# First normalisation, low-rank and beta products of token groups 1 to 3 made inside the head loop's first three steps

**Trace summary.** The page is one execution under the profiler, slowest core; times in us unless marked ns, Lnnn a source line. Parts: engine busy times, 40 slices in busy tenths (PEclk is TensorE's granted clock), DMA queues, the critical chain, the costliest instruction groups (busy, mean ns, idle before and its releaser), DMA issues. The chain is left out here.

```text
span 2532.0 us, 48447 instructions
## 1 busy us (share of the span) xinstructions
PE 2161.7 (85%) x11776; PEld 1596.5 (63%) x11776; DVE 1852.2 (73%) x4684; ACT 1655.8 (65%) x3946; POOL 1446.0 (57%) x1780
## 2 busy tenths in 40 slices
PE   6788888888888888888888888888888884889999
PEld 4566666666666666666666666666666663455555
DVE  3688888888888888888888888888888885641111
ACT  3777777777777777777777777777777761331111
POOL 3566666666676767676666666666666662210000
PEclk8899999999999999999999999999999995899999
DMA  1000000000000000000000000000000002000000
GB/s 51 1 11 4 11 4 10 4 10 4 10 4 10 4 10 4 10 4 10 4 10 4 10 4 10 4 10 4 10 4 10 4 1 53 1 0 9 8 8 8
DMA packets 46927, 22.38 MB, mean 9 GB/s; under 512 B 18305, under 2 KB 45441, under 8 KB 46721
## 3 DMA queue, kind: packets, MB, share of 16 engines
q1 hardware_dynamic: 46720, 20.55, 3.0%
HBM read 18.44 MB, written 2.10 MB: 8 GB/s over the span
## 5 line engine op out<-in xcount | busy, mean ns | idle before, releaser
L561 DVE SCALAR_TENSOR_TENSOR conv<-pj,taps,conv 128x510 f32<-128x510 f32 (+2 forms) x768 | 577.3, 752 | 79.2 <-ACT conv L756 64.5
L478 POOL TENSOR_TENSOR scan<-halves,scan 128x256 f32<-128x256 f32 x448 | 333.2, 744 | 408.7 <-ACT halves L746 408.6
L955 PE MATMUL xb<-a_lev,lT 128*128 128x128 f32 x1792 | 302.1, 291 | 169.3 <-issue 121.3
L955 PEld LDWEIGHTS xb<-a_lev,lT 128*128 128x128 f32 x1792 | 241.2, 192 | 293.7 <-issue 152.6
L923 PE MATMUL pj<-normT,w_in 128*128 128x512 f32 x768 | 371.9, 607 | 41.3 <-DVE conv L561 39.5
L489 POOL TENSOR_TENSOR a_lev<-a_own,masks 128x768 f32<-128x768 f32 (+1 forms) x128 | 264.7, 2089 | 227.9 <-DVE a_own L703 227.9
L498 POOL TENSOR_TENSOR eP<-eT,halves 128x256 f32<-128x256 f32 x448 | 348.9, 785 | 0.0
L974 PE MATMUL xb<-eP,halves 128*128 128x128 f32 x1792 | 294.4, 287 | 46.1 <-POOL eP L498 27.6
L481 POOL TENSOR_TENSOR scan<-halves 128x256 f32<-128x256 f32 x448 | 311.1, 694 | 0.0
L746 ACT ACTIVATE halves<-scan 128x512 f32<-128x512 f32 x448 | 298.4, 666 | 1.4 <-POOL scan L481 1.4
L598 DVE COPY_PREDICATED mix_own<-masks,xb 128x256 f32<-128x256 uint32 x448 | 271.0, 605 | 24.7 <-PE xb L974 22.5
(11 more groups left out here) (147 smaller groups left out, 4552.5 us busy)
## 6 DMA issues: line engine op xcount, KB each, us to landing
w_in<-in_L_attn_Ww SPq DMA_DIRECT2D x16, 128.0 KB, 2.2
w_in<-in_L_attn_Wk SPq DMA_DIRECT2D x16, 128.0 KB, 2.2
w_in<-in_L_attn_Wq SPq DMA_DIRECT2D x16, 128.0 KB, 2.2
w_in<-in_L_attn_Wv SPq DMA_DIRECT2D x16, 128.0 KB, 2.2
wo_raw<-in_L_attn_Wo SPq DMA_DIRECT2D x16, 128.0 KB, 2.0
out<-resid SPq DMA_DIRECT2D x4, 512.0 KB, 2.9
resid<-in_L_attn_hidden_states SPq DMA_DIRECT2D x1, 1536.0 KB, 8.2
wf<-in_L_attn_Wf SPq DMA_DIRECT2D x16, 64.0 KB, 1.9
```

The source lines that it names most:

```text
L478: pool.tensor_tensor(walk(line, 0, (2 * h, P // h), (TT + h, 2), (1, h)), packed(half(i, k)[:, 0:SEQ], k), walk(line, h, (2 * h, P // h), ...
L561: dve.scalar_tensor_tensor(dst, src, taps[:, n, KW - 1 - back:KW - back], dst, ALU.mult, ALU.add).then_inc(conv_done, 1)
L955: last = pe.matmul(xb[0][:, cols(n)], lT[:, k % 3, n, :], a_lev[:, k, n, :], start=True, stop=True)
```

**Starting point.**

| what | value |
|---|---|
| median of 3 runs (lowest, highest) | 2535.86 us (2532.87, 2536.3) |
| the profiled execution's own time | 2533.48 us |
| its span | 2532.0 us |
| TensorE matmul busy (PE) | 2161.7 us, 85% |
| TensorE weight load busy (PEld) | 1596.5 us, 63% |
| VectorE busy (DVE) | 1852.2 us, 73% |
| ScalarE busy (ACT) | 1655.8 us, 65% |
| GpSimd busy (POOL) | 1446.0 us, 57% |
| mean granted TensorE clock | 0.977 |

**Task.**

```python
h = _layernorm(x)                      # (x - mean) / sqrt(var + 1e-5)
q, k, v, w = [silu(conv(h @ Wn)) for each of Wq, Wk, Wv, Ww]
w = l2norm(w)
g = jax.nn.log_sigmoid(h @ Wf1 @ Wf2)  # f1T holds h @ Wf1, transposed
beta = jax.nn.sigmoid(h @ Wb)
gate = h @ Wg1 @ Wg2 + bg2             # g1T holds h @ Wg1, transposed
o = gsa2_scan(q, k, v, w, g, beta)
x = x + (o * rsqrt(mean(o * o) + EPS) * norm_w * sigmoid(gate)) @ Wo
x = x + ffn(_layernorm(x))
```

**Modification.** The group's chain is cut into pieces: statistics and scaling (VectorE), the power (GpSimd), and per 128 columns the turning (TensorE) and the copy (ScalarE). Group 0 goes through them in front of the loop, with its own low-rank and beta products. Step u of the first three steps does the pieces of group u+1 among the level loop's work (`group_ahead`), all five through the PSUM bank `ob`. Beta is stored raw, and its sigmoid is taken group by group in the step that uses it. The low-rank weights get their own buffers. GpSimd builds the masks in front of the loop after group 0's power alone, and VectorE and ScalarE wait for them inside the loop. The diff, cut to its core:

```diff
@@ -122,66 +122,73 @@
...
+            def vector_stats(self, dve, g, first=None, rest=None):
+                if first is not None:
+                    dve.wait_ge(first if g == 0 else rest, 16)
+                for c in range(NC):
+                    dve.bn_stats(stats[:, c, :], resid[:, bass.ds(g * NC + c, 1), :].rearrange("p a d -> p (a d)")
+                                 ).then_inc(self.stats_ready, 1)
+                for c in range(NC):
+                    at_least(dve, self.stats_ready, g * NC + (c + 1))
+                    dve.sem_inc(self.stats_seen, 1)
+                    dve.bn_aggr(moments[:, c, :], stats[:, c, :]).then_inc(self.moments_ready, 1)
+                at_least(dve, self.moments_ready, g * NC + NC)
+                dve.tensor_scalar(var_eps[:, :], moments[:, :, 1], 1e-5, None, ALU.add
+                                  ).then_inc(self.var_ready, 1)
+
+            def vector_scale(self, dve, g):
+                dve.wait_ge(self.rstd_ready, g + 1)
+                at_least(dve, self.turned, g * KT)
+                for c in range(NC):
+                    dve.tensor_scalar(normed[:, c, :],
+                                      resid[:, bass.ds(g * NC + c, 1), :].rearrange("p a d -> p (a d)"),
+                                      moments[:, c, 0:1], rstd[:, c:c + 1], ALU.subtract, ALU.mult
+                                      ).then_inc(self.normed_ready, 1)
+
...
+            def pool_group(self, pool, g):
+                pool.wait_ge(self.var_ready, g + 1)
+                pool.tensor_tensor(rstd[:, :], var_eps[:, :], minus_half[:, 0:NC], ALU.pow
+                                   ).then_inc(self.rstd_ready, 1)
+
...
+            def turn(self, pe, bank, g, k):
+                at_least(pe, self.normed_ready, g * NC + NC)
+                for c in range(NC):
+                    last = pe.transpose(bank[:, c * P:(c + 1) * P], normed[:, c, k * P:(k + 1) * P], ident[:, :])
+                last.then_inc(self.turned, 1)
+
...
+            def copy_group(self, act, bank, g, k, mirrored=False):
+                at_least(act, self.turned, g * KT + (k + 1))
+                if mirrored:
+
+                    act.activation(normT[:, k, bass.ds(g * TT, SEQ)], backwards(bank[:, 0:SEQ], SEQ), ACT.Copy)
+                    act.activation(normT[:, k, bass.ds(g * TT + SEQ, SEQ)], bank[:, SEQ:TT], ACT.Copy
+                                   ).then_inc(self.norm_done, 1)
+                else:
+                    act.activation(normT[:, k, bass.ds(g * TT, TT)], bank[:, :], ACT.Copy
+                                   ).then_inc(self.norm_done, 1)
+
...
@@ -352,6 +364,10 @@
             return walk(ident[:, :], 0, (0, NC), (1, P))
+
+        def norm_ahead(a):
+
+            return a is not None and isinstance(a.g, int) and a.u < NP - 1
         def run(engine_step):
@@ -371,11 +387,11 @@
                 sp.dma_start(resid[:, NC:, :], x_v[:, NC:, :]).then_inc(x_rest, 16)
-                sp.dma_start(conv[:, 0, 0:HID].rearrange("p (k c) -> p k c", k=KT),
+                sp.dma_start(low_w[:, 0],
                              Wf1.rearrange("(k p) c -> p k c", p=P)).then_inc(const_in, 16)
-                sp.dma_start(conv[:, 1, 0:HID].rearrange("p (k c) -> p k c", k=KT),
+                sp.dma_start(low_w[:, 1],
                              Wg1.rearrange("(k p) c -> p k c", p=P)).then_inc(const_in, 16)
-                sp.dma_start(conv[:, 2, 0:KT * H].rearrange("p (k c) -> p k c", k=KT),
+                sp.dma_start(beta_w[:, :, :],
                              Wb.rearrange("(k p) c -> p k c", p=P)).then_inc(const_in, 16)
@@ -429,12 +445,12 @@
                                    pattern=[[-1, P]], channel_multiplier=1).then_inc(const_ready, 1)
-                norm.pool(pool)
+                norm.pool_group(pool, 0)
                 pool.wait_ge(anti_zero, 1)
                 pool.affine_select(out=anti[:, :], in_=anti[:, :], compare_op=ALU.not_equal, fill=float(P), base=1 - P,
                                    pattern=[[1, P]], channel_multiplier=1).then_inc(masks_ready, 1)
-                same = halves[:, 0, :, 0:P]
+                same = halves[:, 1, :, 0:P]
                 pool.memset(same, 1.0).then_inc(same_ready, 1)
@@ -498,6 +514,8 @@
                                            ).then_inc(ep_done, 1)
+                    if norm_ahead(a):
+                        norm.pool_group(pool, a.u + 1)
                     if b is not None:
@@ -527,6 +545,8 @@
                         at_least(pool, vt_read, a.times(1, -1))
+                        if isinstance(a.g, int):
+                            pool.wait_ge(beta_ready, a.u + 1)
                         bt = beta[:, a.g, a.u * NC:(a.u + 1) * NC] if isinstance(a.g, int) else \
@@ -539,8 +559,8 @@
             def _(dve):
-                norm.vector(dve, x_first, x_rest)
-                dve.wait_ge(masks_ready, 9)
+                norm.vector_stats(dve, 0, x_first, x_rest)
+                norm.vector_scale(dve, 0)
                 dve.wait_ge(const_ready, 1)
@@ -602,6 +622,8 @@
                                             ).then_inc(mix_read, 1)
+                    if norm_ahead(a):
+                        norm.vector_stats(dve, a.u + 1, x_first, x_rest)
                     if b is not None and b.u == 0:
@@ -665,6 +687,8 @@
                             tap_back(a, n, back)
+                        if k == 0 and norm_ahead(a):
+                            norm.vector_scale(dve, a.u + 1)
                     if b is not None:
@@ -693,6 +717,8 @@
                         at_least(dve, scores_ready, a.times(1, -1))
+                        if isinstance(a.g, int) and a.u == 0:
+                            dve.wait_ge(masks_ready, 9)
                         at_least(dve, own_read, a.times(1, 1))
@@ -708,22 +734,23 @@
             def _(act):
-                def low_copies(g):
-                    for n in range(2):
-                        at_least(act, low_full, g * 2 + (n + 1))
-                        if n == 0:
-                            act.activation(f1T[:, bass.ds(g * TT, TT)], xb[0][:, :], ACT.Copy).then_inc(low_read, 1)
-                        else:
-                            act.activation(g1T[:, bass.ds(g * TT, SEQ)], backwards(xb[1][:, 0:SEQ], SEQ), ACT.Copy)
-                            act.activation(g1T[:, bass.ds(g * TT + SEQ, SEQ)], xb[1][:, SEQ:TT], ACT.Copy
-                                           ).then_inc(low_read, 1)
-                norm.scalar(act, [pj[0], pj[1]], low_copies, mirrored=True)
-                act.wait_ge(masks_ready, 9)
-                act.wait_ge(beta_full, 1)
-                act.wait_ge(const_in, 64)
-                act.activation(beta[:, :, :], lb[:, 0:NCH * H].rearrange("p (c h) -> p h c", h=H), ACT.Sigmoid
-                               ).then_inc(low_read, 1)
+                def low_copy(g, n, bank):
+                    act.wait_ge(low_full, 3 * g + n + 1)
+                    if n == 0:
+                        act.activation(f1T[:, cols(g, TT)], bank[:, :], ACT.Copy).then_inc(low_read, 1)
+                    elif n == 1:
+                        act.activation(g1T[:, cols(2 * g, SEQ)], backwards(bank[:, 0:SEQ], SEQ), ACT.Copy)
+                        act.activation(g1T[:, cols(2 * g + 1, SEQ)], bank[:, SEQ:TT], ACT.Copy).then_inc(low_read, 1)
+                    else:
+                        act.activation(beta[:, :, cols(g, NC)], bank[:, 0:NC * H].rearrange("p (c h) -> p h c", h=H),
+                                       ACT.Copy).then_inc(low_read, 1)
+                norm.copy_group(act, pj[0], 0, 0, True)
+                norm.copy_group(act, pj[1], 0, 1, True)
+                low_copy(0, 0, xb[0])
+                low_copy(0, 1, xb[1])
+                low_copy(0, 2, lb)
                 def step(act, a, b, c, d):
@@ -777,6 +804,17 @@
                                        ).then_inc(lev_read, 1)
+                    def group_ahead(k):
+                        if not norm_ahead(a):
+                            return
+                        if k < KT:
+                            norm.copy_group(act, ob, a.u + 1, k, True)
+                        else:
+                            low_copy(a.u + 1, k - KT, ob)
+                    if norm_ahead(a) and a.u == 1:
+                        act.wait_ge(masks_ready, 9)
                     tap(b, V)
@@ -792,6 +830,10 @@
                                        fb[:, :].rearrange("p (s t) -> p s t", s=NS), ACT.Sigmoid).then_inc(f_read, 1)
+                        if isinstance(a.g, int):
+                            act.wait_ge(low_read, 3 * a.u + 3)
+                            act.activation(beta[:, :, cols(a.u, NC)], beta[:, :, cols(a.u, NC)], ACT.Sigmoid
+                                           ).then_inc(beta_ready, 1)
                     turned(0)
@@ -804,10 +846,12 @@
                     turned(2)
+                    group_ahead(0)
                     silu(a, W)
                     keep_half(b, 5)
```

(96 more changed lines are left out.)

**Effect.** Run time went up by 2.8%.

The changed kernel takes 2609.6 us (median of 4 runs, 2602.3 to 2617.45) against 2535.06 us: 1.0285 times the time before, 95% interval 1.0268 to 1.0301. It is slower by 2.9%. The profiled execution took 2608.56 us with a span of 2607.1 us; the mean granted clock fell from 0.977 to 0.963.

What follows compares the result with a forecast made beforehand. One chain of TensorE and ScalarE work was taken to bound the kernel ahead of the head loop. Starting 26.2 us earlier, less 18.5 us given back in three steps, nets 7.7 us: 2528 us against 2535.06, range 2518 to 2536.

Steps and rivals of the forecast that it cites:

- From the fourth step on nothing changes.: Head loop after its first three steps: no change in time, so no term in the sum.
- Ahead of the loop: Only token group 0 stays in front, so the loop's first product starts near 19.2 us, not 45.39: 26.2 us earlier.
- The work given back: First three steps: 7.1 us of TensorE work added to each, costing 7.5, 5.5 and 5.5 us, 18.5 us together.
- TensorE's gaps: Steps 1 and 2: TensorE busy 14.18 us of 20 in one stretch, yet extra pieces cost 5.5 us per step.
- a higher clock: Granted 0.83 from 80 to 100 us; a busier TensorE could keep it higher, shifting the time a few microseconds.
- The net gain: Whole kernel: 26.2 us earlier start less 18.5 us given back in the first three steps, 7.7 us.
- The strongest way to a slower kernel: Alternation through ob drops TensorE's clock to half; 21 us moved work doubles, plus waits: about 2544 us; slower, chance 0.07.

**Why the prediction was wrong.**

The forecast was 2528 us, faster by 0.3%; the kernel took 2609.6 us, slower by 2.9%.

**The step that failed: "From the fourth step on nothing changes."** Its work does not change: the head loop's TensorE code is the same 1558 instructions. Its place does. Work moved from a short loop in front into written-out steps put 71 to 72 more TensorE instructions ahead of the head loop. In that place 13 of its 14 back branches had to fetch the loop's code again: 135 packets on the instruction queue in place of 17, TensorE's branch lasting 4.6 to 5.4 us in place of 0.22, a second stop 8 instructions later, and a granted clock of 0.76 for the 14 us around the branch. A round took 133.1 us in place of 126.8. The loop lost 83.6 us, and that is the main cause of the outcome. The kernel before with nothing but 71 idle waits at the head of TensorE's list took 2617.16 us, with 40 of them 2536.93 us, and the changed kernel with 40 such waits there 2526.78 us.

This agrees in part with the Trainium skill, Runtime: NRT & Kernel Launch, Instruction fetch mechanics: it gives TensorE 128 KiB for instructions, refilled in order in 16 KiB blocks of 256 instructions. As an estimate from that, the loop's 1558 instructions (six blocks and 22 more) touched seven blocks in the kernel before and eight in the changed one, and eight are the whole 128 KiB; that this is the rule is argued, not isolated by a run. The same section has a taken branch stall when its target lies outside the current window of two pages. There the trace differs and decides: the kernel before goes back six blocks, by the same estimate, at each branch in 0.22 us without a packet.

**Ahead of the loop: right in kind.** The forecast had the loop start 26.2 us earlier; it started 23.9 us earlier (21.51 against 45.39 us). The 2.3 us that are missing come ahead of it: group 0's four scalings took 2.91 us in place of 1.38, the turning began at 10.62 in place of 8.96, and its low-rank products took 6.57 us in place of 5.10. Against that its beta products took 1.85 us where 2.4 were allowed.

**The work given back: right in kind, too large.** Forecast were 7.5, 5.5 and 5.5 us for the first three steps, 18.5 us. Measured from the loop's first product on, between the products that open each next step in both kernels (`pj<-normT,w_in`), they were 5.6, 2.0 and 5.3 us, 13.0 us. The second step was the one mis-sized most. The forecast took it that part of the work would go into TensorE's gaps; the stretches show otherwise. Here are the three steps, before and then after (length, busy time (x instructions) of PE, PEld, DVE, ACT, POOL, clock, DMA, GB/s):

```profile
45.39:63.67 18.28, 11.33 (x34) 7.38 (x35) 6.71 (x10) 9.24 (x22) 4.04 (x6) 0.78 0.00 0
63.67:92.16 28.49, 21.70 (x96) 15.13 (x95) 15.96 (x38) 21.27 (x52) 16.19 (x20) 0.84 0.00 1
92.16:126.52 34.36, 27.14 (x147) 20.14 (x145) 26.88 (x64) 24.22 (x60) 21.59 (x28) 0.90 0.00 1
```

```profile
21.51:45.41 23.90, 17.86 (x69) 10.83 (x68) 8.00 (x14) 13.24 (x33) 4.08 (x6) 0.88 0.00 1
45.41:75.88 30.47, 23.91 (x127) 16.45 (x127) 20.31 (x51) 23.79 (x61) 16.29 (x20) 0.98 0.00 1
75.88:115.59 39.71, 32.78 (x178) 23.57 (x177) 30.57 (x77) 26.86 (x69) 22.85 (x29) 0.91 0.00 1
```

In the second step TensorE's time without a product hardly fell (6.8 to 6.6 us), and its busy time rose by only 2.2 us with about 7 us of work added, while the granted clock rose from 0.84 to 0.98. By an estimate from these rows the higher clock was worth some 4 us of TensorE's time there (0.14 of 28.49 us); no run isolates it. The forecast had allowed for a higher clock, by a few microseconds, but put no term for it into its sum.

The net gain ahead of the loop's first branch was 10.9 us where 7.7 were forecast. With the loop's code in another place the whole kernel kept most of it: 0.9966 times the time before (0.9954 to 0.9978), 8.6 us. That this comes near the forecast 2528 us is partly luck, as too large a gain in front and too large a loss in the steps cancel in part.

**The strongest way to a slower kernel** was named as a clock at its half level through the moved work, 2544 us. (No sum for that figure is given; 21 us on top of 2528 would be 2549 us.) That did not come: from 80 to 100 us the clock was 0.83 in both kernels, and in each of the first three steps it was at least as high as before. What came was 75 us of a kind that the page of before does hint at, with its line for an instruction queue, and that the prediction did not ask about.

**Still open:** why single rounds escape (one of 14 in the changed kernel, two of 14 in the kernel before with 71 waits), which block is thrown out by which, and whether the number of blocks touched or the distance from the loop's first instruction to the next edge is the rule. No run isolates these.

**What to carry to other kernels.**

When a change adds or removes instructions ahead of a long loop, look at the loop's back branch in the trace, even if its body is untouched. Here an idle time marked "issue" at the first products of a round, together with more packets on an instruction queue (135 in place of 17), was the mark of a loop whose code is fetched anew. Before judging such a change, time it once more with a few dozen idle instructions in front of the loop; here that was worth 82.8 us, over seven times the 10.9 us that the change itself gained ahead of its back branch. The untouched loop can tip within a few dozen instructions: with 40 added in front the kernel before took 2536.93 us, with 71 it took 2617.16 us.

**What the hardware showed that was not expected.**

- TensorE's record of a branch stands ahead of work that comes earlier in the program: in the changed kernel it began at 268.64 us while products went on starting until 269.99. Places in the code have to be counted from the branch's end; counting by time put the block's edge at 33 instructions in place of 8 and misled the expectations that were built on it.
- Twenty idle waits inside the body, ahead of the branch, came with longer refetching rounds in the changed kernel, about 134.3 us against 133.1: the branch lasted 3.4 to 4.3 us, but the idle time before the next product was up to 5.2 us in place of 4.1. In the kernel before the same 20 waits, with 51 in front, left a refetching round at about 133.3 us, as with 71 in front and none in the body. Why the two differ is not shown.
- VectorE's four scalings of 128x256 took 2.91 us while GpSimd was building the masks, and 1.38 us for group 0 before, when it was not. In the kernel before, the last group's four took 2.25 us at 23.48 us, with the masks under way. The two happen together; no run isolates them.
